# Two 128x1024 flips per tile: TensorE and VectorE against transposing DMA transfers

### What is the reference?

```python
# x: (32, 2048, 1024) f32; 16 heads of 64; INNER = 4096
def attn(x):
    q, k, v = x @ Wq.T, x @ Wk.T, x @ Wv.T            # split into heads
    s = where(mask, q @ k.T * 64**-0.5, -inf)         # |i-j| <= 128, plus row 0 and column 0
    return (softmax(s) @ v) @ Wo.T
def ffn(x):                                           # ternary weights, 8-bit activations
    return bitlinear(silu(bitlinear(x, w_gate)) * bitlinear(x, w_up), w_down)
x = x + layernorm(attn(layernorm(x)))
x = x + layernorm(ffn(layernorm(x)))
```

### Which lines change?

The identity matmuls and VectorE copies of both flips go, with their fills of the three work banks of PSUM. SyncE queues a transposing SBUF-to-SBUF transfer of 128 x 1024 bf16 for each instead: `flip_x(p + 4)` at the head of period `p`, `flip_o(T - 1)` at the head of unit 1, behind the weight load of unit 0. TensorE waits on the transfers' semaphores. `AO` becomes two buffers, so that VectorE may write the next tile while the last is being flipped. The identity `Ib` is left out.

```diff
@@ -113,17 +113,10 @@
             if is_tile(T) and T % NT == 1:
                 for c in range(3):
                     self.take("vb", T // NT, c)
-        if u == 1 and is_tile(T - 1):
-            self.take("o", T - 1, 0)
-            self.take("o", T - 1, 1)
         if u == 2 and is_tile(T):
             self.take("q0s", T)
-        if u == 2 and is_tile(p + 4):
-            self.take("x", p + 4, 0)
         if u == 3 and is_tile(T):
             self.take("q0a", T)
-        if u == 3 and is_tile(p + 4):
-            self.take("x", p + 4, 1)
         if is_tile(p):
             self.take("qk", p // 4, 4 * (p % 4) + u)
         if u < 2 and is_tile(p):
@@ -227,14 +220,6 @@
                                    stop=(c == tiles[-1][0]))
         mm.then_inc(sem["valued"], 1)
 
-    def flip(key, src):
-        n = fill[key]
-        take(n)
-        for j in range(4):
-            mm = t_.matmul(bank(h, n)[:, 128 * j:128 * (j + 1)],
-                           src[:, 128 * j:128 * (j + 1)], h.Ib[:], start=True, stop=True)
-        mm.then_inc(sem["fill"], 1)
-
     def mini_scores(T):
 
         n = fill["q0s", T]
@@ -285,22 +270,16 @@
                     take(n)
                     t_.matmul(bank(h, n)[:, 0:w], h.row0[:], h.Vt[:, o:o + w], start=True,
                               stop=True).then_inc(sem["fill"], 1)
-            if u == 1 and is_tile(T - 1):
-                t_.wait_ge(sem["normed"], 4 * T)
-                for g in range(2):
-                    flip(("o", T - 1, g), h.AO[:, 512 * g:512 * (g + 1)])
             if u == 2 and is_tile(T):
                 mini_scores(T)
             if u == 3 and is_tile(T):
                 mini_values(T)
-            if u >= 2 and is_tile(p + 4):
-                t_.wait_ge(sem["xhat"], p + 5)
-                flip(("x", p + 4, u - 2), h.xh[(p + 4) % 2][:, 512 * (u - 2):512 * (u - 1)])
             if is_tile(p):
                 m = p // 4
-                for i in range(4 * m, 4 * m + 4):
-                    evicted(("x", i, 0))
-                    evicted(("x", i, 1))
+                if p % 4 == 0 and u == 0:
+                    for i in range(4 * m, 4 * m + 4):
+                        fl, val = dma_slot("xflip", i + 1, 4)
+                        t_.wait_ge(sem[fl], val)
                 c = 4 * (p % 4) + u
                 n = fill["qk", m, c]
                 w, ld = (h.wkT, "wkld") if c < 8 else (h.wqT, "wqld")
@@ -329,8 +308,8 @@
                                    start=(kc == 0), stop=(kc == HC - 1))
                 mm.then_inc(sem["fill"], 1)
             if u >= 2 and is_tile(T - 1):
-                evicted(("o", T - 1, 0))
-                evicted(("o", T - 1, 1))
+                fl, val = dma_slot("oflip", T, 2)
+                t_.wait_ge(sem[fl], val)
                 n = fill["wo", T - 1, u - 2]
                 if T == 1:
                     t_.wait_ge(sem["wold" + str(u - 2)], 16)
@@ -386,7 +365,8 @@
         q = h.statsA[j % 2]
         v.wait_ge(sem["rstd1"], j + 1)
         if j >= 2:
-            v.wait_ge(sem["fill"], fill["x", j - 2, 1] + 1)
+            fl, val = dma_slot("xflip", j - 1, 4)
+            v.wait_ge(sem[fl], val)
         v.tensor_scalar(h.xh[j % 2][:], h.xt[j % 3][:], q[:, 12:13], q[:, 15:16],
                         ALU.subtract, ALU.mult).then_inc(sem["xhat"], 1)
 
@@ -424,8 +404,11 @@
         av = h.AV[:, 0:260].rearrange("p (a b) -> p a b", b=130)
         rc = h.rec[U % 2].rearrange("p (a e) -> p a e", e=2)
         then(v.reciprocal(rc, av[:, :, 0:130:129]))
+        if T >= 2 and u == 0:
+            fl, val = dma_slot("oflip", T - 1, 2)
+            v.wait_ge(sem[fl], val)
         v.tensor_tensor(
-            h.AO[:, 256 * u:256 * (u + 1)].rearrange("p (a e d) -> p a e d", e=2, d=64),
+            h.AO[T % 2][:, 256 * u:256 * (u + 1)].rearrange("p (a e d) -> p a e d", e=2, d=64),
             av[:, :, 1:129].rearrange("p a (e d) -> p a e d", d=64),
             rc.unsqueeze(3).broadcast_to([128, 2, 2, 64]), ALU.mult,
         ).then_inc(sem["normed"], 1)
@@ -492,20 +475,8 @@
                 if is_tile(T) and T % NT == 1:
                     first_keys(T // NT)
             if u == 1:
-                if is_tile(T - 1):
-                    for g in range(2):
-                        ps, empty = filled(("o", T - 1, g))
-                        v.tensor_copy(h.AOT[:, 512 * g:512 * (g + 1)],
-                                      ps[:]).then_inc(empty, 1)
                 if is_tile(T - 2):
                     norm_o(T - 2, 128, h.pj[T % 2], h.statsB[T % 2])
-            if u >= 2 and is_tile(p + 4):
-                j, g = p + 4, u - 2
-                ps, empty = filled(("x", j, g))
-                v.tensor_copy(
-                    h.xhT[j // 4 % 2].rearrange("p (kc i c) -> p kc i c", i=4, c=128)[
-                        :, 4 * g:4 * g + 4, j % 4, :],
-                    ps.rearrange("p (j c) -> p j c", c=128)).then_inc(empty, 1)
             if u == 2 and is_tile(p + 5):
                 norm_x(p + 5)
             if u == 3 and p in h.plan.means:
@@ -651,10 +622,30 @@
                                                1024 * cc:1024 * (cc + 1)],
                     ).then_inc(sem[ld], 16)
 
+    def flip_x(j):
+        q.wait_ge(sem["xhat"], j + 1)
+        if j >= 8:
+            q.wait_ge(sem["fill"], plan.fill["v", 4 * (j // 4) - 5, 1] + 1)
+            q.wait_ge(sem["fill"], plan.fill["qk", j // 4 - 2, 15] + 1)
+        fl, _ = dma_slot("xflip", j + 1, 4)
+        q.dma_start(out=h.xhT[j // 4 % 2].rearrange("p (kc i c) -> p kc i c", i=4, c=128)[
+                        :, :, j % 4, :],
+                    in_=h.xh[j % 2][:], transpose=True).then_inc(sem[fl], 16)
+
+    def flip_o(T):
+        q.wait_ge(sem["normed"], 4 * T + 4)
+        if T >= 1:
+            q.wait_ge(sem["fill"], plan.fill["wo", T - 1, 1] + 1)
+        fl, _ = dma_slot("oflip", T + 1, 2)
+        q.dma_start(out=h.AOT.rearrange("p (hc c) -> p hc c", c=128), in_=h.AO[T % 2][:],
+                    transpose=True).then_inc(sem[fl], 16)
+
     load_x(0)
     load_x(1)
     for p in range(FIRST, LAST + 1):
         T = p - ATT
+        if is_tile(p + 4):
+            flip_x(p + 4)
         if is_tile(p + 7):
             load_x(p + 7)
         if is_tile(T - 1):
@@ -671,6 +662,8 @@
             for k in range(3):
                 load_w(k)
         for u in range(4):
+            if u == 1 and is_tile(T - 1):
+                flip_o(T - 1)
             if (p, u) in plan.jobs:
                 kind, mi, ti = plan.jobs[p, u]
                 k = plan.job_no[p, u]
@@ -720,10 +713,9 @@
                 in_=src[:, 512 * hf:512 * (hf + 1)].rearrange("(kc p) o -> p kc o", p=128),
             ).then_inc(sem[ld + str(hf)], 16)
 
-    for buf, val in ((h.Ib, 1.0), (h.I16, 1.0)):
-        done(g.memset(buf[:], val))
-        done(g.affine_select(buf[:], buf[:], [[-1, 128]], ALU.is_equal, 0.0,
-                             channel_multiplier=1))
+    done(g.memset(h.I16[:], 1.0))
+    done(g.affine_select(h.I16[:], h.I16[:], [[-1, 128]], ALU.is_equal, 0.0,
+                         channel_multiplier=1))
     for buf, val in ((h.onesf32, 1.0), (h.onesb, 1.0), (h.b1536, MAGIC), (h.cm12, EXPOFF),
                      (h.cm1536, -MAGIC), (h.c_eps, EPS), (h.czero, 0.0), (h.cmagic, -MAGIC23),
                      (h.K0bd, 0.0), (h.Q0bd, 0.0), (h.Vt, 1.0), (h.row0, 0.0),
@@ -1089,7 +1081,7 @@
         + [n + str(i) for n, k in (("empty", NW), ("wkld", 2), ("wvld", 2), ("wqld", 2),
                                    ("wold", 2), ("wld", 3), ("xld", 3), ("xrld", 2),
                                    ("x1st", 2), ("wtst", 2), ("x1ld", 6), ("wguld", 8),
-                                   ("wdld", 8), ("outst", 2))
+                                   ("wdld", 8), ("outst", 2), ("xflip", 4), ("oflip", 2))
            for i in range(k)])
 
 
@@ -1117,7 +1109,6 @@
         def sb(name, shape, dt):
             return es.enter_context(nc.sbuf_tensor(name, shape, dt))
 
-        h.Ib = sb("Ib", [128, 128], BF16)
         h.I16 = sb("I16", [128, 128], FP16)
         h.onesf32 = sb("onesf32", [128, 128], F32)
         h.onesb = sb("onesb", [128, 128], BF16)
@@ -1162,7 +1153,7 @@
             h.acc0 = sa("acc0", [128, 32], F32)
             h.AO0T = sa("AO0T", [128, HC * 4], BF16)
             h.rec = [sa(f"rec{i}", [128, 4], F32) for i in range(2)]
-            h.AO = sa("AO", [128, 1024], BF16)
+            h.AO = [sa(f"AO{i}", [128, 1024], BF16) for i in range(2)]
             h.AOT = sa("AOT", [128, 1024], BF16)
             h.pj = [sa(f"pj{i}", [128, 1024], BF16) for i in range(2)]
             h.xr = [sa(f"xr{i}", [128, 1024], F32) for i in range(2)]
```

### What does the profiler show before the change?

The page is one execution under the profiler, slowest core; times in us unless marked ns, Lnnn a source line. Parts: engine busy times, 40 slices in busy tenths (PEclk is TensorE's granted clock), DMA queues, the critical chain, the costliest instruction groups (busy, mean ns, idle before and its releaser), DMA issues.

```text
span 4301.6 us, 82106 instructions; the slowest of 8 cores (4293.8 to 4301.7 us)
## 1 busy us (share of the span) xinstructions
PE 4121.5 (96%) x28322; PEld 2056.7 (48%) x28322; DVE 2444.7 (57%) x5877; ACT 2091.2 (49%) x2782; POOL 282.0 (7%) x198
## 2 busy tenths in 40 slices
PE   5999999999997799999999999999999999999998
PEld 2555455455454344444444444444444444444444
DVE  3666666666655455555555555555555555555554
ACT  3777677677665243443434344443443434344343
POOL 2012112122221000000000000000000000000000
PEclk9999999999998899999999999999999999999999
DMA  9444554445421400000000000000000000000000
GB/s 207 154 153 156 160 160 156 159 154 171 156 92 51 137 16 20 18 16 23 16 23 16 16 23 16 23 16 16 22 16 23 16 23 16 16 23 16 23 11 20
DMA packets 117085, 273.74 MB, mean 64 GB/s; under 512 B 10188, under 2 KB 51148, under 8 KB 116688
## 3 DMA queue, kind: packets, MB, share of 16 engines
q1 hardware_dynamic: 108368, 260.10, 18.7%
q0 software_dynamic: 8320, 8.39, 1.4%
HBM read 213.93 MB, written 62.91 MB: 64 GB/s over the span
## 4 chain that ended last, share of the span: by engine, by line
PE 94%; DVE 2%; ACT 2%; issue 1%; POOL 1%; DMA 0%; DVEq 0%; POOLq 0%; ACTq 0%; SPq 0%
PE PA L867 20%; PE W L311 11%; PE PC L838 10%; PE PE L845 10%; PE PF L845 10%; PE PD L838 10%; PE W L339 5%; PE W L327 5%; PE PB L818 3%; PE S L196 2%; PE AV L225 2%; PE W L234 2%; ACT xqT L1000 1%; PE W L273 1%; PE AV L221 1%
## 5 line engine op out<-in xcount | busy, mean ns | idle before, releaser
L867 PE MATMUL PA<-wd_sb,hqT 128*128 128x512 fp8e4 x4096 | 967.8, 379 | 3.0 <-ACT d_sb L1020 1.8
L867 PEld LDWEIGHTS PA<-wd_sb,hqT 128*128 128x128 bf16 x4096 | 379.1, 98 | 366.1 <-issue 3.3
L1041 ACT ACTIVATE hqT<-PB,cm 128x512 bf16<-128x512 f32 x512 | 349.4, 682 | 364.4 <-PE PB L818 361.4
L1029 ACT ACTIVATE gs_sb<-PD,czero,statsC 128x512 bf16<-128x512 f32 x256 | 198.9, 777 | 654.6 <-PE PD L838 650.3
L838 PE MATMUL PC<-wg_sb,xqT 128*128 128x512 fp8e4 x2048 | 485.7, 380 | 2.5 <-ACT xqT L1000 2.5
L845 PE MATMUL PF<-wu_sb,xqT 128*128 128x512 fp8e4 x2048 | 483.9, 379 | 1.7 <-DVE Hb L974 1.7
L845 PE MATMUL PE<-wu_sb,xqT 128*128 128x512 fp8e4 x2048 | 485.2, 380 | 0.0
L838 PE MATMUL PD<-wg_sb,xqT 128*128 128x512 fp8e4 x2048 | 483.9, 379 | 0.0
L1029 ACT ACTIVATE gs_sb<-PC,czero,statsC 128x512 bf16<-128x512 f32 x256 | 198.9, 777 | 579.8 <-PE PC L838 579.7
L974 DVE SCALAR_TENSOR_TENSOR Hb<-gs_sb,statsC,PF 128x512 bf16<-128x512 bf16 x256 | 190.7, 745 | 492.5 <-PE PF L845 492.5
L974 DVE SCALAR_TENSOR_TENSOR Hb<-gs_sb,statsC,PE 128x512 bf16<-128x512 bf16 x256 | 191.3, 747 | 475.6 <-PE PE L845 456.4
(11 more groups left out here) (145 smaller groups left out, 4721.1 us busy)
## 6 DMA issues: line engine op xcount, KB each, us to landing
xt<-x SPq DMA_DIRECT2D x64, 512.0 KB, 7.1
wld<-wg SPq DMA_DIRECT2D x64, 512.0 KB, 4.2
xr<-x SPq DMA_DIRECT2D x64, 512.0 KB, 7.7
wld<-wu SPq DMA_DIRECT2D x64, 512.0 KB, 4.0
wld<-wd SPq DMA_DIRECT2D x64, 512.0 KB, 3.9
y<-out_sb SPq DMA_DIRECT2D x64, 512.0 KB, 2.9
x1t<-x1d SPq DMA_DIRECT2D x64, 256.0 KB, 3.2
x1d<-x1s SPq DMA_DIRECT2D x60, 256.0 KB, 5.4
```

Of the source, the lines that this page charges most:

```text
L867: mm = t_.matmul(ps["PA"][:, 512 * hf:512 * (hf + 1)], h.hqT[c % 4][:, 128 * j:128 * (j + 1)], h.wd_sb[:, H * ic + 512 * hf:H * ic + 512 * ...
L1029: s_.activation(h.gs_sb[b % 2][:], h.gate_ps[b % 2], AF.Silu, scale=h.statsC[t % 4][:, 17:18], bias=h.czero[:]).then_inc(sem["silu"], 1)
L1041: s_.activation(h.hqT[c % 4][:], ps["PB"][:, 512 * (u % 2):512 * (u % 2) + 512], AF.Identity, bias=h.cm1536[:]).then_inc(sem["flip_e"], 1)
```

### What were the times without the change?

| | before |
|---|---|
| runs, us | 4303.97, 4305.03, 4541.35; median 4305.03 |
| the profiled execution: time / span of the slowest core, us | 4304.18 / 4301.7 |
| granted TensorE clock, mean, of the 8 cores | 0.989 to 0.992 |
| busy share of the span: PE / PEld / DVE / ACT / POOL | 96% / 48% / 57% / 49% / 7% |

### What was expected?

TensorE was taken to set the pace; of 88 us of flips, 75 us were counted as gained if the transfers are hidden, so 4305 - 75 = 4230 us, range 4200 to 4430.

### Faster or slower?

Change in run time: -0.33%.

The changed kernel takes 4291.35 us (median of 7 runs, lowest 4283.97), the kernel before on the same chip 4303.97 us (7 runs). The ratio is 0.9967, with a 95% interval of 0.9951 to 0.9983: some 14 us faster, a third of a per cent.

What follows compares the result with a forecast made beforehand.

Steps and rivals of the forecast that it cites:

- TensorE sets the pace, work taken off it is time gained: Attention block after its first slice: TensorE 90% or more busy, VectorE and ScalarE at six or seven tenths.
- part of the waits for `AO` returns at the next values: Wait before the second flip, 3.2 us in 400 us, goes, but part of it returns at the next values.
- The size of the flips, 88 us from the busy times of 400 us: Flip matmuls on TensorE: 0.77 + 0.61 = 1.38 us per tile, 88 us for 64 tiles.
- The input rows have over a period of slack: Row flips as transfers: hidden, since the input rows have over a period of slack.
- 5.5 us to land against 7.3 us of slack between `AO` and its projection, so it just fits: Output flip: fits about 7.3 us of slack if a transpose moves about as fast as a 5.5 us plain copy.
- The rival, a transposing transfer at twice a plain one's time: Output flip lands after 11 us, stalling 64 projections by 3.7 us: about 4465 us; slower by over 2% given 0.34.

Runs made afterwards that it cites:

- the reordered kernel: Changed kernel with first four row flips on TensorE, row loads queued behind the output's flip, and stores of 128 rows: 4223.9 and 4224.9 us.

### Why was the prediction right in direction and wrong in size?

The forecast was 4230 us, 75 us gained, with a range of 4200 to 4430 and "within 2%" as the likeliest outcome. Measured was 4291 us: inside the range, faster, within 2%, but with 14 us gained (ratio 0.9967, interval 0.9951 to 0.9983) and not 75.

- **Main cause.** Moving the flips to transfers took 73 us of TensorE's work away, and 60 us net came back as idle TensorE, because the flips' transfers landed late beside and behind others: it started 19 us later, and it waited 49 us in front of output projections, where 12 us of waits for `AO` had gone. It was not the cost of a transposing transfer by itself. With the first four row flips back on TensorE, the row loads queued behind the output's flip, and a store of 127 rows made one of 128, the kernel took 4224 us against 4304 before and 4291 as changed.
- **"TensorE sets the pace, work taken off it is time gained": right.** Busy TensorE fell by 73.1 us. With the queue put in order, the time fell by 80 us in all. Whether the same edits of the queue would have sped up the kernel before was not tried; its trace shows no wait of TensorE for a transfer from 100 to 1400 us. The remark that part of the waits for `AO` returns at the next values was right too: 12.4 us in front of the output's flips went, and waits for `AO` in front of values rose from 10.0 to 19.5 us.
- **The size of the flips, 88 us from the busy times of 400 us: too large as a sum.** The flips' records overlap those of their neighbours; counted without overlap the flips filled 38.5 us (attention output) and 32.6 us (rows), 71.1 in all, and 4.0 of these ran at the start where TensorE idled anyway. That the forecast of 75 us came near the 80 of the reordered kernel is in part luck: there 67 us are flips, and 12 us are other matmuls, chiefly keys, queries and projections, that filled less time without flips beside them, which the forecast did not count and no run explains. This is not the step that failed.
- **"The input rows have over a period of slack": the step that failed at the start.** That holds in the steady state. The first four tiles have none: no key matmul can run until they are flipped, and just then the projection weights are still landing (until 67.9 us). The four flips landed 13 to 20 us after their issue, normalizations waited for the flip two tiles back to free its buffer (20.7 us in three waits), and the first key matmul moved from 49.9 to 69.0 us. With only these four flips put back on TensorE it stood at 49.2 us and the kernel took 4269 to 4271 us, some 17 to 21 us less.
- **"5.5 us to land against 7.3 us of slack between `AO` and its projection, so it just fits": the step that failed in the steady state.** The typical case was right, 5.0 us median landing and some 7 us of slack in the loaded stretch. But a median says nothing of the three in ten that are late: 19 of 64 landed too late on the slowest core, up to 10.9 us after issue, and TensorE waited 48.7 us. The queue's order could have been read from the code of the changed kernel: the flip goes behind two row loads, a store, the row flip and one or two weight loads. With the two row loads queued behind it and nothing else changed, these waits fell to 21.0 us and the time by 37 us, to 4252 to 4255 us.
- **One store nobody looked at.** The store of a sequence's first tile has 127 rows, and its 127 packets of 84 ns ran one after the other, 10.2 us, while the engines together moved 44 GB/s. The row flip queued behind it landed 12.0 us after its issue and held SyncE for 7.55 us, and the output flip came behind the transfers held up by that: four waits of TensorE of 3.9 to 5.0 us. With all 128 rows stored, these four vanish and the time falls by 29 us, to 4261 to 4263 us. The Trainium skill, DMA: Bandwidth & Descriptors, in the section on why a DMA increments its semaphore by 16 and not by 1, says that a copy of 127 partitions is put on a single engine; the trace agrees (one packet every 80 ns, against some 2 us for the packets of a whole 128-row store). Whether the flips were late through that engine or through SyncE being held was not tried apart.
- **The rival, a transposing transfer at twice a plain one's time: not borne out.** With the weight loads over it landed in 3.1 us; loaded, in 5.1 us beside 5.4 us for a plain store of the same size. The Trainium skill, Advanced Engine Details and Errata, X-Bar Transpose (TRN2), says that transposing transfers are as fast as regular ones on this chip; the landings agree. Its load on the engines was higher: from 600 to 1000 us the flips were 14% of the queue's bytes and 27% of its packets' time, some of it waiting. Landings of 11 us did occur, as a tail and not as the rule.
- **A second loss behind each wait.** From 100 us to the last query matmul TensorE's granted clock was at its lower level (1.2 GHz) for 34 to 51 us, by core, in the changed kernel, 14 to 27 us before, and 14 to 27 us again with the three edits. On the changed kernel's slowest core each of the 13 slow stretches begins within 2 us of the end of a TensorE wait of 2.2 to 5.1 us. That fits what taking waits away gave: with 128 rows stored, the waits for `AOT` on this core fell by 24.6 us and the slow clock from 48 to 38 us, half of which difference is lost time, and its span fell by 31 us.

### What carries over to other kernels?

A transfer that the busiest engine waits for is to be judged by its latest landing, not its median: list what is queued ahead of it, period by period, before it is put on the queue, and queue transfers with slack behind it. Moving work from an engine to the DMA paid here where a lead was built in; the first tiles have none, and leaving them on the engine was worth 17 to 21 us. The last tile has none either and waited 4.9 us; leaving it on the engine was not tried. A store that cost nothing, here the one of 127 rows, became a wait as soon as something urgent stood behind it.

### What did the runs show of the hardware that was not expected?

- A 128 x 1024 bf16 transpose from SBUF to SBUF landed in 3.0 us at best, and its issue holds SyncE for 1.24 us where a plain 512 KB load takes 0.33. At the start one issue held SyncE for up to 8.1 us, and behind a store of 127 rows for up to 8.5 us.
- The count of packets under 512 B grew by 135,168, which is 128 transfers of 1,056: 1,024 packets of 256 B each and 32 of 4 B. The DMA's busy share in the loaded stretch rose from 57.3% to 72.3%.
- While the 127-row store ran, 19 of the 1,024 packets of the row flip showed 5.5 to 6.3 us each, where the median is 18 ns: most of the 84% DMA share at 44 GB/s is packets waiting, not bytes moving.
